# A decoder kernel whose float16 score operands are stacked another way: Q's halves are copied instead of K's

## The chip, the cores and the metric

One core of a Trainium2 chip runs the whole program. The metric is the device time of one execution in microseconds. Engines are called by their names or by the short forms of the profile: PE (TensorE), PEld (its weight loads), DVE (VectorE), ACT (ScalarE), POOL (GpSimd), SP (SyncE, which issues every DMA here).

## What is computed

Two decoder layers on x of shape (8, 128, 128), each with self-attention, cross-attention and a feed-forward part, and a layer norm behind every part. The change touches only the first self-attention, 16 heads of 64:

```python
xq = jnp.einsum('bsh,oh->bso', x, wq)      # and xk, xv likewise
xq = xq.reshape(bsz, N_HEADS, seqlen, HEAD_DIM)
scores = jnp.einsum('bhid,bhjd->bhij', xq, xk) * SCALE
scores = jax.nn.softmax(scores, axis=-1)
out = jnp.einsum('bhij,bhjd->bhid', scores, xv)
...
x = _layernorm(x + _L0_attn_ref(...), axis=-1)
```

Q and K are kept as a float16 high half and a float16 low half (the rest after rounding), so a score is the sum of four products: high and low of Q with high and low of K. The contraction is only 64 long, so two of these products fit into one matmul over 128 partitions.

## The kernel before

The eight batches are worked in four pairs (`p`, 0 to 3). For a pair, twelve projections `project(p, i)` write PSUM banks: i = 0 to 3 give K, 4 to 7 give Q, 8 to 11 give V. ACT empties a K or Q bank twice into the upper 64 partitions as float16 high parts (L883, two instructions per piece, counted in `qk_hi`), and DVE subtracts to get the low parts (`lower_parts`, L1076, two instructions per piece, counted in `qk_lo` for pair 0 and in `pj_free` later).

All buffers are slices of `arena`, two of each, by the parity of the pair. Before the change `QS` has Q high on partitions 0 to 63 and Q low on 64 to 127, `KA` has K high over K low, and `KB` has K low over K high. `KB` is made of `KA` by two DMAs (L328, L330), 512 KB each. QS with KA gives high by high plus low by low, QS with KB the two mixed products.

A quad `Q` is four heads; a pair has eight quads. `scores_q(Q)` (L547, L548) makes scores with queries on partitions, of which DVE takes row maxima (L1081). `scores_k(Q)` (L561 to L563) makes them again with keys on partitions and adds the negated maximum, ACT takes the exponential (L896), and `weigh` (L579) multiplies with V. V goes through DRAM: SP writes `v_piece` (L333) and reads it back in 16 DMAs per pair (L340).

The order on each engine is the order in which the program is written. A tick `t` of the main loop has `scores_k(t)`, `weigh(t - 1)`, `scores_q(t + 5)`, and the projections of the next pair by the table `PJ`: pieces 0 to 2 in the first tick of a pair, 3 to 5 in the second, 6 and 7 in the third, then one V projection a tick. So `scores_q` of the first quad of the next pair (quads 8, 16, 24) stands at the end of the fourth tick, behind V projection 8, `turn_max` (L591) and `turn_out` (L598). Quads 0 to 4 stand ahead of the loop, behind all twelve projections of pair 0. Parts of later layers fill the ticks by a plan (`TICKS`), which the change does not touch. On SP a pair has the two copies, the two V writes and the 16 V loads, in that order.

Of the kernel before, what the change touches and what calls it, by code (L numbers as in the profile page):

```python
# [14 lines left out]
P = 128  # L15
# [38 lines left out]
def decoder(nc, x_tok, x_T, ctx_T, wq0, wk0, wv0, wo0, xwq0, xbq0, xwk0, xbk0, xwv0, xbv0,  # L54
# [6 lines left out]
    with ExitStack() as ctx:  # L61
# [60 lines left out]
        def part(i, n=4096):  # L122
            return arena[:, i * n:(i + 1) * n]
# [1 line left out]
        def flat(x):  # L125
            return x.rearrange("p a b -> p (a b)")

        KA = [part(0), part(3)]
        KB = [part(1), part(4)]
        QS = [part(2), part(5)]  # L130

# [57 lines left out]
        def s(name):  # L191

            if name not in named:
                named[name] = sem(name)
            return named[name]
# [103 lines left out]
        @block.sync  # L299
        def _(sp):  # L300
            sp.dma_start(xT[:], x_T).then_inc(s("ld_x"), 16)
            for name, i, w in (("ld_wk", 0, wk0), ("ld_wq", 1, wq0), ("ld_wv", 2, wv0)):
                for j in range(2):
                    cols = slice(j * 512, (j + 1) * 512)
                    sp.dma_start(w0[:, i, cols], w[:, cols]).then_inc(s(name + str(j)), 16)
            sp.dma_start(wo[:], wo0).then_inc(s("ld_wo"), 16)
            sp.dma_start(xt[:], x_tok).then_inc(s("ld_wo"), 16)
            sp.dma_start(cT[:], ctx_T).then_inc(s("ld_ctx"), 16)
            for dst, src in ((wx0[:, 0, :], xwq0), (wx0[:, 1, :], xwk0), (wx0[:, 2, :], xwv0),
                             (bx0[:, 0:1], xbq0), (bx0[:, 1:2], xbk0),  # L310
                             (wx1[:, 0, :], xwq1), (wx1[:, 1, :], xwq1s), (wx1[:, 2, :], xwk1),
                             (wx1[:, 3, :], xwk1s), (wx1[:, 4, :], xwv1),
                             (rot_s[:], rot)):
                sp.dma_start(dst, src).then_inc(s("ld_ctx"), 16)
            sp.dma_start(wgu_s[:], wgu).then_inc(s("ld_late"), 16)
            sp.dma_start(wdn_s[:], wdn).then_inc(s("ld_late"), 16)
            for dst, src in ((bvx0[:], xbv0.partition_broadcast(P)), (wge_s[:], wge),
                             (bge_s[:], bge.partition_broadcast(P)),
                             (w1[:, 0:2, :], wqk1), (w1[:, 2, :], wv1), (b1[:], bqk1),
                             (bv1_s[:], bv1.partition_broadcast(P)), (wp1_s[:], wp1),  # L320
                             (bp1_s[:], bp1.partition_broadcast(P)), (decay_s[:], decay)):
                sp.dma_start(dst, src).then_inc(s("ld_mid"), 16)


            for p in range(NPAIR):
                b = p % 2
                sp.wait_ge(s("qk_hi"), 8 * p + 4)
                sp.dma_start(KB[b][64:P, :], KA[b][0:64, :]).then_inc(qk_in[b], 16)  # L328
                sp.wait_ge(*((pj_free[1], 6 * (p - 1) + 2) if p else (s("qk_lo"), 4)))
                sp.dma_start(KB[b][0:64, :], KA[b][64:P, :]).then_inc(qk_in[b], 16)  # L330
                for h in range(2):
                    sp.wait_ge(*((pj_free[1], 6 * (p - 1) + 5 + h) if p else (s("vn_in"), 2 * h + 2)))
                    sp.dma_start(v_piece[2 * p + h].rearrange("n (t c) d -> (n t) (c d)", t=8), v_half(h))\  # L333
                        .then_inc(s(f"v_out{h}"), 16)
                for h in range(2):
                    sp.wait_ge(s(f"v_out{h}"), 16 * (p + 1))
                    if p >= 2:
                        sp.wait_ge(s("pv_done"), QP * (p - 1))
                    for t in range(8):
                        sp.dma_start(V[t::8, b, h * H:(h + 1) * H, 0:DH0],  # L340
                                     v_piece[2 * p + h].rearrange("n (t c) d -> t c n d", t=8)[t])\
                            .then_inc(s(f"v_load{b}{h}"), 16)

            for h in MIDS:
                cols = slice(B0[h] * P, (B0[h] + N[h]) * P)
                for hi_or_lo, slot, src in (("kp_hi", 0, kph), ("kp_lo", 1, kpl)):
                    sp.wait_ge(s(hi_or_lo), h + 1)
                    sp.dma_start(k_piece[h][slot], src[:, cols]).then_inc(s("k_out"), 16)  # L350
                for hi_or_lo, slot, src in (("qp_hi", 0, qph), ("qp_hi", 2, qph), ("qp_lo", 1, qpl)):
                    sp.wait_ge(s(hi_or_lo), h + 1)
                    sp.dma_start(q_piece[h][slot], src[:, cols]).then_inc(s("q_out"), 16)
                sp.wait_ge(s(f"stack_zero{h}"), 1)
                sp.wait_ge(s("k_out"), 32 * (h + 1))
                for r in range(2):
                    sp.dma_start(rows(Kst[h], r), k_piece[h].rearrange("i (d n) t -> (i d) (n t)", d=DH1))\
                        .then_inc(s(f"stack_in{h}"), 16)
                sp.wait_ge(s("q_out"), 48 * (h + 1))
                for r in range(2):  # L360
                    sp.dma_start(rows(Qst[h], r), q_piece[h][r:r + 2].rearrange("i (d n) t -> (i d) (n t)", d=DH1))\
                        .then_inc(s(f"stack_in{h}"), 16)
            for b in range(NB):
                g = LATES[b >= B0[-1]]
                sp.wait_ge(*normalised(g, 2, b - B0[g]))
                sp.dma_start(out[b], xt[:, b, :]).then_inc(s("out_sem"), 16)
            sp.wait_ge(s("out_sem"), 16 * NB)
# [131 lines left out]
        def _(pe):  # L499
# [37 lines left out]
            def scores_q(Q):  # L537

                p, q = Q // QP, Q % QP
                if q == 0:  # L540
                    pe.wait_ge(qk_in[p % 2], 32 * (p // 2 + 1))
                    pe.wait_ge(*((pj_free[1], 6 * (p - 1) + 4) if p else (s("qk_lo"), 8)))
                if Q >= 2:
                    pe.wait_ge(s("max_done"), Q if Q > AHEAD - 1 else Q - 1)
                for h in range(4):
                    n, dst = 4 * q + h, bank(quad_bank(Q))[:, h * P:(h + 1) * P]
                    mm(dst, head(QS[p % 2], n), head(KB[p % 2], n), start=True, stop=False)  # L547
                    m = mm(dst, head(QS[p % 2], n), head(KA[p % 2], n), start=False, stop=True)  # L548
                m.then_inc(s("sq_done"), 1)

            def scores_k(Q):

                p, q, b = Q // QP, Q % QP, Q // 4
                if Q:
                    pe.wait_ge(s("exp_done"), Q)
                else:
                    pe.wait_ge(s("max_done"), 4)
                pe.wait_ge(s("turn_free"), z_max(b) + 1)
                for h in range(4):
                    n, dst = 4 * q + h, bank(3)[:, h * P:(h + 1) * P]  # L560
                    mm(dst, head(KB[p % 2], n), head(QS[p % 2], n), start=True, stop=False)  # L561
                    mm(dst, head(KA[p % 2], n), head(QS[p % 2], n), start=False, stop=False)  # L562
                    m = mm(dst, En[:, n % H, :], MR[:, b % 2, :], start=False, stop=True)  # L563
                m.then_inc(s("sk_done"), 1)

# [296 lines left out]
        def _(act):  # L862
# [11 lines left out]
            def empty_projection(p, i):  # L874
                at = projected_at(p, i)
                src = bank(at).rearrange("p (g n t) -> p g n t", g=2, t=8)
                act.wait_ge(s("proj_done"), NPROJ * p + i + 1)
                if i < 8:
                    if p >= 2:
                        act.wait_ge(s("sk_done"), QP * (p - 1))  # L880
                    dst = by_column((KA, QS)[i // 4][p % 2][0:64, :], i)
                    for a in range(2):
                        m = fn(dst[:, a], src[a * 64:(a + 1) * 64], ACT.Copy)  # L883
                    m.then_inc(s("qk_hi"), 1)
                else:
                    h = (i - 8) // 2
                    if p and i % 2 == 0:
                        act.wait_ge(s(f"v_out{h}"), 16 * p)
                    fn(v_half(h)[:, (i % 2) * 512:(i % 2) * 512 + 512], bank(at), ACT.Copy)\  # L889
                        .then_inc(s("vn_in") if p == 0 else pj_free[i % 2], 1)  # L890
# [151 lines left out]
        def _(dve):  # L1042
# [28 lines left out]
            def lower_parts(p, i):  # L1071
                src = bank(projected_at(p, i)).rearrange("p (g n t) -> p g n t", g=2, t=8)
                dve.wait_ge(s("qk_hi"), 8 * p + i + 1)
                upper, lower = (by_column((KA, QS)[i // 4][p % 2][x, :], i) for x in (slice(0, 64), slice(64, P)))
                for a in range(2):
                    m = tt(lower[:, a], src[a * 64:(a + 1) * 64], upper[:, a], ALU.subtract)  # L1076
                m.then_inc(s("qk_lo") if p == 0 else pj_free[i % 2], 1)
# [353 lines left out]
```

## Time and profile before

| | |
|---|---|
| median of 3 runs | 332.46 us (330.77 to 333.38) |
| the profiled execution | 330.77 us, its span 329.0 us |
| mean granted TensorE clock | 0.902 of full speed |
| busy | PE 250.3 us (76%), PEld 190.5 us (58%), DVE 216.4 us (66%), ACT 148.2 us (45%), POOL 67.0 us (20%) |
| DMA | 22.86 MB, 27679 packets |

Busy time is summed over stages that are bound by different engines. The first 165 us hold the attention of the four pairs, the rest the later layers of the last batches. Times below are counted from the start of the span.

### The profile page before, as it was taken

To read this page: it belongs to the slowest core of one execution; us is meant where nothing else is said; L and a number is where in the kernel's file an instruction comes from. 1 tells how busy PE (TensorE), PEld (TensorE's weight loads), DVE (VectorE), ACT (ScalarE), POOL (GpSimd) and SP (SyncE) were. 2 spreads that over 40 slices of the span, in tenths; PEclk is the share of its full clock that TensorE was granted. 3 is DMA by queue.
4 is the path that set the end of the run, shared out by engine and by line. 5 is a ranking of instruction groups with operands and counts; after the bars stand their busy time and mean duration, and the time that the engine had idled before them with its cause. 6 is when DMAs were issued, how large, how long until landed. Compare 5 with 4: busy or idle time off the path is not lost.

```text
span 329.0 us, 6840 instructions
## 1 busy us (share of the span) xinstructions
PE 250.3 (76%) x2655; PEld 190.5 (58%) x2658; DVE 216.4 (66%) x538; ACT 148.2 (45%) x274; POOL 67.0 (20%) x102
## 2 busy tenths in 40 slices
PE   0858688988999989799967899999886667652430
PEld 0836567878787878687845566666564434240110
DVE  3996995679657996865356656567476756354662
ACT  5864662275437736144422354543525552202651
POOL 8900000000011001171114681352020002021002
PEclk9989999999999999999978999999999995655555
DMA  7985541344133502436000620004000000000011
GB/s 235 388 224 165 121 102 66 115 96 114 66 106 88 130 3 85 130 103 100 2 1 0 134 26 2 0 18 90 0 3 2 1 2 0 0 0 1 0 32 32
DMA packets 27679, 22.86 MB, mean 69 GB/s; under 512 B 19136, under 2 KB 24256, under 8 KB 26944
## 3 DMA queue, kind: packets, MB, share of 16 engines
q1 hardware_dynamic: 27648, 22.43, 25.9%
q8 instruction: 21, 0.34, 0.4%
q14 instruction: 10, 0.08, 0.1%
HBM read 12.20 MB, written 6.03 MB: 55 GB/s over the span
## 4 chain that ended last, share of the span: by engine, by line
PE 48%; DVE 28%; ACT 11%; issue 7%; POOL 3%; DMA 1%; ACTq 0%; DVEq 0%; POOLq 0%
DVE arena L1076 7%; PE PS L506 4%; ACT arena L883 3%; PE PS L683 3%; PE PS L579 3%; PE PS L606 3%; ACT xt L906 3%; PE PS L705 2%; DVE rowmax L1081 2%; PE PS L598 2%; PE PS L547 2%; POOL rstd L433 2%; PE PS L689 2%; PE PS L532 2%; PE PS L688 2%
## 5 line engine op out<-in xcount | busy, mean ns | idle before, releaser
L431 POOL TENSOR_SCALAR shift<-mv 128x3 f32<-128x3 f32 (+2 forms) x15 | 3.6, 240 | 243.2 <-DVE mv L1138 243.2
L1076 DVE TENSOR_TENSOR arena<-PS,arena 64x512 f16<-64x512 f32 x64 | 44.1, 690 | 6.7 <-ACT arena L883 5.1
L883 ACT ACTIVATE arena<-PS 64x512 f16<-64x512 f32 x64 | 37.8, 591 | 19.2 <-PE PS L534 18.4
L532 PE MATMUL PS<-xh,w0l 128*128 128x256 f32 x64 | 21.7, 339 | 17.0 <-DVE w0l L1067 9.5
L962 ACT ACTIVATE PT<-PS 128x512 f32<-128x512 f32 x32 | 19.1, 595 | 34.2 <-PE PS L689 34.1
L906 ACT ACTIVATE xt<-res,shift,rstd 128x128 f32<-128x128 f32 x42 | 17.7, 483 | 32.6 <-POOL shift L434 32.5
L1211 DVE TENSOR_REDUCE rowmax<-PS 128x4 f32<-128x512 f32 x32 | 21.9, 688 | 13.5 <-PE PS L691 13.1
L896 ACT ACTIVATE PT<-PS 128x512 f32<-128x512 f32 x32 | 19.1, 597 | 16.0 <-PE PS L563 14.5
L532 PEld LDWEIGHTS PS<-xh,w0l 128*128 128x128 f32 x64 | 13.4, 209 | 19.4 <-DVE arena L1076 9.7
L579 PE MATMUL PS<-V,PT 128*64 128x68 f32 x512 | 22.2, 229 | 1.9 <-DVE On L1105 1.9
L561 PE MATMUL PS<-arena 128*128 128x128 f16 x128 | 23.3, 221 | 0.3 <-DVE MR L1088 0.3
L1081 DVE TENSOR_REDUCE rowmax<-PS 128x4 f32<-128x512 f32 x32 | 21.7, 684 | 2.1 <-PE PS L548 1.7
L562 PE MATMUL PS<-arena 128*128 128x128 f16 x128 | 23.1, 219 | 0.0
L563 PE MATMUL PS<-MR,En 128*128 128x128 f16 x128 | 23.1, 219 | 0.0
L579 PEld LDWEIGHTS PS<-V,PT 128*64 128x64 f32 x512 | 17.8, 136 | 6.8 <-issue 2.2
L889 ACT ACTIVATE VN<-PS 128x512 f32<-128x512 f32 x16 | 9.6, 597 | 25.4 <-PE PS L526 25.4
L533 PE MATMUL PS<-xl,w0h 128*128 128x256 f32 x64 | 19.2, 300 | 0.0
L534 PE MATMUL PS<-xh,w0h 128*128 128x256 f32 x64 | 19.1, 299 | 0.0
L547 PE MATMUL PS<-arena 128*128 128x128 f16 x128 | 17.8, 221 | 0.9 <-DVE rowmax L1081 0.9
L689 PE MATMUL PS<-MR,En 128*128 128x128 f16 x128 | 17.7, 219 | 0.0
L548 PE MATMUL PS<-arena 128*128 128x128 f16 x128 | 17.6, 219 | 0.0
L606 PE MATMUL PS<-wo,OT 128*128 128x128 f32 x128 | 16.6, 284 | 0.1
(206 smaller groups left out, 652.1 us busy)
## 6 DMA issues: line engine op xcount, KB each, us to landing
arena<-arena SPq DMA_DIRECT2D x8, 512.0 KB, 5.1
v_piece<-VN SPq DMA_DIRECT2D x8, 512.0 KB, 2.7
V<-v_piece SPq DMA_DIRECT2D x64, 64.0 KB, 2.5
arena<-k_piece SPq DMA_DIRECT2D x4, 192.0 KB, 4.4
arena<-q_piece SPq DMA_DIRECT2D x4, 192.0 KB, 6.3
q_piece<-VN SPq DMA_DIRECT2D x6, 96.0 KB, 1.7
xT<-x_T SPq DMA_DIRECT2D x1, 512.0 KB, 3.8
w<-wk SPq DMA_DIRECT2D x2, 256.0 KB, 4.6
```

What stands on the lines that cost most here:

```text
L532: mm(dst, w0l[:, w, g], xh[:, x], start=True, stop=False)
L547: mm(dst, head(QS[p % 2], n), head(KB[p % 2], n), start=True, stop=False)
L561: mm(dst, head(KB[p % 2], n), head(QS[p % 2], n), start=True, stop=False)
L562: mm(dst, head(KA[p % 2], n), head(QS[p % 2], n), start=False, stop=False)
L563: m = mm(dst, En[:, n % H, :], MR[:, b % 2, :], start=False, stop=True)
L579: m = mm(bank(4)[h * 64:h * 64 + 64, first:first + VN_COLS], PT[:, Q % SLOTS_PT, n * P + a * 64:n * P + a * 64 + 64], V[:, p % 2, 4 * q + ...
L606: m = mm(bank(5)[:, 0:P], OT[:, b % 2, g, :], wo[:, g, :], start=(g == 0), stop=(g == G - 1))
L689: m = mm(part_, En[:, n, :], MR[:, b % 2, :], start=False, stop=(h == 3))
L883: m = fn(dst[:, a], src[a * 64:(a + 1) * 64], ACT.Copy)
L906: fn(xt[:, b, :], res[:, b, :], ACT.Identity, bias=shift[:, b:b + 1], scale=rstd[:, b:b + 1]).then_inc(s(f"xn{g}"), 1)
L1076: m = tt(lower[:, a], src[a * 64:(a + 1) * 64], upper[:, a], ALU.subtract)
L1081: V_.reduce_max(rowmax[:, 4 * Q:4 * Q + 4], tok(bank(quad_bank(Q))), AX_X)\
```

## The change

`QS` and `KB` go. Q is held in two buffers, each with the same half twice: `QA` is Q high over Q high, `QB` Q low over Q low. K is held once, `KA`, K high over K low. QA with KA gives Q high with both halves of K, QB with KA gives Q low with both. ACT writes Q high to the upper partitions of `QA`, DVE writes Q low to the upper partitions of `QB`, and one DMA each copies the upper half of a buffer to its lower half. Both copies have the line L330 in the changed program. The first waits for `qk_hi` of all eight pieces (before: of four), the second for the eighth low piece (before: the fourth). PE's wait for the eighth low piece ahead of a pair's first quad goes; its wait for both copies (`qk_in`) stays.

```diff
-        KA = [part(0), part(3)]
-        KB = [part(1), part(4)]
-        QS = [part(2), part(5)]
+        QA = [part(0), part(3)]
+        QB = [part(1), part(4)]
+        KA = [part(2), part(5)]
...
-                sp.wait_ge(s("qk_hi"), 8 * p + 4)
-                sp.dma_start(KB[b][64:P, :], KA[b][0:64, :]).then_inc(qk_in[b], 16)
-                sp.wait_ge(*((pj_free[1], 6 * (p - 1) + 2) if p else (s("qk_lo"), 4)))
-                sp.dma_start(KB[b][0:64, :], KA[b][64:P, :]).then_inc(qk_in[b], 16)
+                lower = (pj_free[1], 6 * (p - 1) + 4) if p else (s("qk_lo"), 8)
+                for (split, count), dst in (((s("qk_hi"), 8 * p + 8), QA), (lower, QB)):
+                    sp.wait_ge(split, count)
+                    sp.dma_start(dst[b][64:P, :], dst[b][0:64, :]).then_inc(qk_in[b], 16)
...
                     pe.wait_ge(qk_in[p % 2], 32 * (p // 2 + 1))
-                    pe.wait_ge(*((pj_free[1], 6 * (p - 1) + 4) if p else (s("qk_lo"), 8)))
...
-                    mm(dst, head(QS[p % 2], n), head(KB[p % 2], n), start=True, stop=False)
-                    m = mm(dst, head(QS[p % 2], n), head(KA[p % 2], n), start=False, stop=True)
+                    mm(dst, head(QB[p % 2], n), head(KA[p % 2], n), start=True, stop=False)
+                    m = mm(dst, head(QA[p % 2], n), head(KA[p % 2], n), start=False, stop=True)
...
-                    mm(dst, head(KB[p % 2], n), head(QS[p % 2], n), start=True, stop=False)
-                    mm(dst, head(KA[p % 2], n), head(QS[p % 2], n), start=False, stop=False)
+                    mm(dst, head(KA[p % 2], n), head(QB[p % 2], n), start=True, stop=False)
+                    mm(dst, head(KA[p % 2], n), head(QA[p % 2], n), start=False, stop=False)
...
-                    dst = by_column((KA, QS)[i // 4][p % 2][0:64, :], i)
+                    dst = by_column((KA, QA)[i // 4][p % 2][0:64, :], i)
...
-                upper, lower = (by_column((KA, QS)[i // 4][p % 2][x, :], i) for x in (slice(0, 64), slice(64, P)))
+                upper = by_column((KA, QA)[i // 4][p % 2][0:64, :], i)
+                lower = by_column((KA[p % 2][64:P, :], QB[p % 2][0:64, :])[i // 4], i)
```

On SP, at pair 0, behind the last loads of weights, the difference between the two programs is this (`arena<-arena` is a copy, in brackets the semaphore it waits on; `vn_in` counts emptied V banks):

```order
 L322 DMA bp_s<-bp 128x128
 L322 DMA decay_s<-decay 128x128
-L328 DMA arena<-arena 64x4096 [waits qk_hi]
+L330 DMA arena<-arena 64x4096 [waits qk_hi]
 L330 DMA arena<-arena 64x4096 [waits qk_lo]
 L333 DMA v_piece<-VN 128x1024 [waits vn_in] x2
```

The places in the queue stay; what moved is the count at which each copy's semaphore lets it go, which such rows don't print.

On PE, at quad 8, the first of pair 1, before (`norm_done`, `turn_free` are signals of DVE):

```order
L579 MATMUL PS<-V,PT 64x68 [waits norm_done,v_load00,exp_done]
L579 MATMUL PS<-V,PT 64x68 x7
L598 MATMUL PS<-ident,On 128x128 [waits norm_done,turn_free]
L598 MATMUL PS<-ident,On 128x128 x3
L547 MATMUL PS<-arena 128x128 [waits max_done,pj_free1,qk_in1]
L548 MATMUL PS<-arena 128x128
```

and in the changed program, where lines behind the removed one have a number one lower:

```order
L578 MATMUL PS<-V,PT 64x68 [waits norm_done,v_load00,exp_done]
L578 MATMUL PS<-V,PT 64x68 x7
L597 MATMUL PS<-ident,On 128x128 [waits norm_done,turn_free]
L597 MATMUL PS<-ident,On 128x128 x3
L546 MATMUL PS<-arena 128x128 [waits max_done,qk_in1]
L547 MATMUL PS<-arena 128x128
```

Nothing changed place on PE; the wait on `pj_free1` is gone from the first matmul and the wait on the copies stays.

## Rows read from the trace of the kernel before

**Rows 1.** Page, part 4: the chain that ended last, by engine.

```profile
PE 48%; DVE 28%; ACT 11%; issue 7%; POOL 3%; DMA 1%; ACTq 0%; DVEq 0%; POOLq 0%
```

**Rows 2.** Waits of PE from 26 to 160 us: total, times, longest.

```profile
PE PS L532 <- DVE arena L1076: 7.5, 12, 1.7
PE PS L591 <- DVE rowmax L1081: 1.5, 1, 1.5
```

**Rows 3.** Page, part 6: DMA issues, KB each, median us to landing.

```profile
arena<-arena SPq DMA_DIRECT2D x8, 512.0 KB, 5.1
v_piece<-VN SPq DMA_DIRECT2D x8, 512.0 KB, 2.7
```

**Rows 4.** Line L328 alone, its issue at 39.06 us.

```profile
DMA to landing us min/median/max: 4.3/4.3/4.3
```

**Rows 5.** Line L330 alone, all four issues.

```profile
DMA to landing us min/median/max: 4.7/5.1/5.6
```

**Rows 6.** SP in order of time: start us, us, issues.

```profile
25.28 2.49 SPq L333 DMA_DIRECT2D v_piece<-VN  x2
27.95 11.07 SPq L340 DMA_DIRECT2D V<-v_piece  x16
39.06 0.61 SPq L328 DMA_DIRECT2D arena<-arena  x1
41.19 0.50 SPq L330 DMA_DIRECT2D arena<-arena  x1
```

**Rows 7.** DVE in order of time, last low pieces of pairs 0 to 3.

```profile
14.34 11.37 DVE L1076 TENSOR_TENSOR arena<-PS,arena 64x512 f16<-64x512 f32 x16
...
45.60 2.93 DVE L1076 TENSOR_TENSOR arena<-PS,arena 64x512 f16<-64x512 f32 x4
...
79.47 2.82 DVE L1076 TENSOR_TENSOR arena<-PS,arena 64x512 f16<-64x512 f32 x4
...
115.85 2.81 DVE L1076 TENSOR_TENSOR arena<-PS,arena 64x512 f16<-64x512 f32 x4
```

**Rows 8.** ACT in order of time, last high pieces of pairs 0 to 3.

```profile
11.11 9.91 ACT L883 ACTIVATE arena<-PS 64x512 f16<-64x512 f32 x16 [0.94 <-PE PS L534]
...
45.92 1.19 ACT L883 ACTIVATE arena<-PS 64x512 f16<-64x512 f32 x2 [0.33 <-PE PS L534]
...
79.19 1.19 ACT L883 ACTIVATE arena<-PS 64x512 f16<-64x512 f32 x2 [0.23 <-PE PS L534]
...
114.85 1.19 ACT L883 ACTIVATE arena<-PS 64x512 f16<-64x512 f32 x2
```

**Rows 9.** PE in order of time, first matmul of quads 0, 8, 16, 24.

```profile
26.63 0.23 PE L547 MATMUL PS<-arena 128*128 128x128 f16 x1
...
51.66 0.22 PE L547 MATMUL PS<-arena 128*128 128x128 f16 x1
...
85.34 0.22 PE L547 MATMUL PS<-arena 128*128 128x128 f16 x1
...
122.19 0.22 PE L547 MATMUL PS<-arena 128*128 128x128 f16 x1
```

**Rows 10.** The chain in order of time, right behind quad 8.

```profile
52.27 0.28 PE PS L524
```

**Rows 11.** DVE in order of time, in the tick behind quad 8.

```profile
54.38 0.18 DVE L1104 RECIPROCAL rec<-PS 128x4 f32<-128x4 f32 x1 [1.23 <-PE PS L579]
```

**Rows 12.** PE in order of time, first matmuls behind its two idle stretches.

```profile
21.58 0.47 PE L524 MATMUL PS<-w0l,xh 128*128 128x512 f32 x1 [3.56 <-DVE arena L1076]
...
169.47 0.86 PE L617 MATMUL PS<-ident,xt 128*128 128x128 f32 x2 [2.54 <-ACT xt L906]
```

**Rows 13.** Stretches of PE: us, busy us, granted clock, DMA share, GB/s.

```profile
22.00:22.50 0.50, 0.50 (x3) 0.64 1.03 229
...
25.50:26.00 0.50, 0.50 (x3) 0.94 0.00 0
...
169.00:175.00 6.00, 5.47 (x24) 0.50 0.00 0
```

## The prediction

> **What bounds the kernel now.** I read the chain of waits first, by engine: TensorE holds 48% of it, VectorE 28%, ScalarE 11%, DMA 1% [rows 1]. So no transfer ends late today, and a change that touches only the start times of two copies per pair can give nothing back; it can only cost. Then I read who TensorE waits for between 26 and 160 us, the stretch in which these copies are used. The list has eight entries, all on VectorE or ScalarE and none on a DMA. The longest is the projection waiting for L1076 to empty a bank (7.5 us in 12 pieces) [rows 2]. The waits on `qk_in` that stand ahead of quads 0, 8, 16 and 24 therefore cost nothing now, and the question is how much slack they have. For that the reader needs three times per pair: when L883 and L1076 finish the pieces that a copy reads, how long a copy takes to land, and when TensorE comes to the quad.
>
> **How long a copy takes.** The eight 512 KB copies of `arena` take 5.1 us in the median, the equally large writes of `v_piece` 2.7 us [rows 3]. The copy that had the rings nearly to itself (the one issued at 39.06) landed in 4.3 us [rows 4]. The second copies took 4.7 to 5.6 us [rows 5]. In pair 1 they were issued 2.1 us apart [rows 6], so the second landed at least 2.1 + 4.7 = 6.8 us after the first was issued. I use two rules from this: alone 4.3 us from the issue; behind the other copy 6.9 us from the issue of the first, whichever is later.
>
> The Trainium skill ("DMA: Bandwidth & Descriptors", section Anatomy of one DMA) gives about 2.0 us plus bytes over 436 GB/s, which is an estimate of 3.2 us for 512 KB; the rows disagree, 4.3 us being the least seen for such a copy. The Trainium skill ("SBUF — State Buffer", Door 1: The DMA port swizzle) has partitions 0 to 63 reach only half of the 16 ports, which would double the data part to an estimate of 4.4 us in all, and by that the trace agrees. By the first figure the four stalls below would come to 2.3 + 0.1 + 0.2 + 0 us, by the second they stay as I work them out.
>
> **What moves.** Number and shape of the matmuls, weight loads, activations and VectorE pieces stay: 8 matmuls per quad in `scores_q`, 12 in `scores_k`, 64 activations of L883 and 64 pieces of L1076. I put the swap of stationary and moving operands at 0; a gain is excluded, because both orders load a stationary tile for every matmul. L1076 writes partitions 0 to 63 for Q instead of 64 to 127, same form, 0 (no row shows a price by partition; bound 0 to a few hundredths of a microsecond each, 32 pieces, which I leave to the range).
>
> What matters is what the copies wait for. Before, both read K, the first four pieces of a pair. Now both read Q, the last four, and the second copy starts only after the eighth piece of L1076, which is the very instruction that TensorE's second wait stood for. Landing time that used to run under pieces 4 to 7 now comes behind them.
>
> Pair 0. L1076 runs its 16 instructions from 14.34 for 11.37 us, so the eighth piece ends at 25.71 [rows 7]. The Q-high copy can go at 21.02, after L883 [rows 8], and is down before. The Q-low copy is issued at 25.75; alone it lands at 30.05, and the V write issued half a microsecond behind it may press on it, so I take 4.6 us: 30.35 (4.3 to 5.6 us: 30.05 to 31.35). TensorE comes to quad 0 at 26.63 [rows 9]. Stall 3.7 us (3.4 to 4.7).
> On SP the two V writes and the 16 loads from `v_piece` are queued behind the copy. The first V write was issued at 25.28 and becomes 26.3, the loads follow from 27.95 to 39.02 [rows 6] and shift by about as much as TensorE does. SP's wait moves past nothing else.
>
> Pair 1. L1076 ends at 45.60 + 2.93 = 48.53 [rows 7], L883 at 45.92 + 1.19 = 47.11 [rows 8]. The first copy is issued at 47.15, the second at 48.57. Landing: the later of 48.57 + 4.3 = 52.9 and 47.15 + 6.9 = 54.05. TensorE comes to quad 8 at 51.66 [rows 9]. Stall 2.4 us (1.2 to 3.2: alone 4.3 us, or 2.1 + 5.6 = 7.7 us behind the first issue).
> Pair 2. L1076 ends at 82.29, L883 at 80.38; landing at the later of 86.6 and 87.3; quad 16 at 85.34: stall 2.0 us (1.3 to 2.8).
> Pair 3. L1076 ends at 118.66, L883 at 116.04; landing by either rule at 123.0, and I take 123.2, a little more, since both meet; quad 24 at 122.19: stall 1.0 us (0.8 to 2.1) [rows 7 to 9].
>
> Does such a stall reach the end? TensorE's queue is in order, so behind quad 8 stand the V projection, `scores_k` of quad 4, `weigh`. Everything that VectorE and ScalarE do next needs one of these. The chain behind quad 8 is TensorE itself, starting with L524 at 52.27 [rows 10], and VectorE sits idle 1.23 us there for L579 [rows 11]: it is already the one that waits, and has nothing to catch up with. So the stalls pass through in full: 3.7 + 2.4 + 2.0 + 1.0 = 9.1 us.
>
> **The clock.** TensorE was idle 3.56 us before 21.58 and 2.54 us before 169.47 [rows 12]. The granted clock went to 0.64 at 22.0 to 22.5, then stood at half (1.2 GHz) and was back at 0.94 from 25.5 on; the second time it stood at half through 169 to 175 [rows 13]. It held through the 1.5 us idle before L591 [rows 2]. The new gap before quad 0 is 3.7 us, as long as the first of these, so I expect a fall to 1.2 GHz there, of about the length of the first, 3.4 us. At half speed such a stretch returns at most 1.7 us of work if TensorE is what all wait for; the length of the second fall, some 6.5 us, would make it 3.3 us. Some of the work right behind quad 0 is VectorE's maxima and does not slow down, so I take 1.5 us, a little below 1.7, with bounds 0 and 3.3.
>
> **Sum.** 9.1 + 1.5 = 10.6 us. The profiled execution took 330.77 us (span 329.0), so the changed kernel would take 341.4; against the median of the runs, 332.46, it would be 343.1. The profiled one is the fastest of three, so I put 342.5.
>
> **Rivals.**
> Clock holds: the stall before quad 0 does not trip it, and only the 9.1 us remain: 339.9 to 341.6. For it: the gap lies between two dense stretches. Against: the first of the two falls [rows 12, 13]. Chance 0.25.
> More falls: in pair 1 TensorE has already idled 1.5 us before L591 [rows 2], then works 1.5 us and idles 2.4 us more. If the clock falls there and in pair 2, each time 3.4 us at half speed in a stretch where TensorE is the bound, 1.7 us each: 344.8 to 346.5, with pair 3 up to 348. Against: a gap of 1.5 us did nothing alone. Chance 0.17.
> Pair stalls given back: TensorE waits 7.5 us in all for L1076 in the projection ticks; if VectorE could run ahead during the stalls, the 5.4 us of pairs 1 to 3 would vanish and 5.2 remain: 336.0 to 337.7. Against: VectorE's pieces need the very projections that stall. Chance 0.08.
> Not slower: the copies land like the V writes of the same size, 2.7 us [rows 3]. Place: the landing of the Q-low copy. Pair 1 then lands at 51.3, ahead of 51.66, pairs 2 and 3 likewise; only pair 0 keeps 28.45 - 26.63 = 1.8 us, too short for the clock: 332.6 to 334.3, within 1%. It decides below 51.66 - 48.57 = 3.1 us of landing, and no copy was under 4.3. For it: the Q-low copy of pair 0 finds idle rings. By the 2.0 us plus bytes of the Trainium skill ("DMA: Bandwidth & Descriptors", Anatomy of one DMA) it would be nearly this case (an estimate of 2.6 us lost). Chance 0.05.
> That the change does not do what it says is excluded by the order of SP and of TensorE: the copies wait on `qk_hi` and on the last piece, quads 0 and 8 on `qk_in`.
>
> **How the numbers follow.** Main forecast (stalls and one fall) 0.44, clock holds 0.25, more falls 0.17, given back 0.08, not slower 0.05, something that makes it faster 0.01. The range 338 to 347.5 holds the first two and most of the third, with the bounds of landing times (stalls 6.7 to 12.8 us together, rarely all at one end); it leaves out about 2 in 10. 1% (3.3 us) is about what a measurement of this kernel can tell from no change: faster by more than that 0.01, within it 0.06, slower 0.93.
>
> **What would show it.** In the changed kernel: TensorE's list of waits gets a DMA entry for the first matmul of `scores_q`, four pieces, about 3.7, 2.4, 2.0 and 1.0 us, 9 us in all; the chain shows `arena` copies; the granted clock is half for some 3 us after quad 0 starts near 30.4; L1076, L883 and the matmuls keep their durations; V loads are not waited for. I would be wrong if the copies land in under 4 us, if TensorE reaches quads 8, 16 and 24 later than reckoned for another reason, or if the stalls are there and the end does not move.

## The result and the profile of the changed kernel

| | before | changed |
|---|---|---|
| median of 4 runs each | 332.45 us (330.77 to 333.38) | 343.01 us (341.83 to 344.07) |
| ratio, 95% interval | | 1.0341 (1.0301 to 1.0381) |
| span of the profiled execution | 329.0 us | 342.6 us |
| mean granted TensorE clock in it | 0.902 | 0.881 |

The changed kernel is 3.4% slower, 10.6 us by the medians. The two profiled executions lie further apart, 13.6 us: the profiled one of before is the fastest of its runs, that of the changed kernel took 344.39 us, more than its median. The record of the result holds ten executions of the changed kernel in all, 341.83 to 344.76 us, with a median of 343.84.

The chain that ended last, from part 4 of the changed kernel's page, by engine and by line, answers to [rows 1]:

```profile
PE 46%; DVE 25%; ACT 12%; DMA 7%; issue 6%; POOL 3%; ACTq 0%; DVEq 0%; POOLq 0%
DVE arena L1076 7%; DMA arena<-arena 6%; PE PS L506 4%; ACT arena L882 4%; PE PS L682 3%; PE PS L578 3%; PE PS L605 3%; ACT xt L905 3%; PE PS L546 2%; PE PS L704 2%; PE PS L547 2%; POOL rstd L433 2%; PE PS L532 2%; PE PS L688 2%; PE PS L687 2%
```

DMA has gone from 1% of the chain to 7%, and 6% of it is the copies. What TensorE waited for between 26 and 175 us (total, times, longest) answers to [rows 2]:

```profile
PE PS L546 <- DMA arena<-arena: 8.0, 4, 3.7
PE PS L532 <- DVE arena L1076: 7.0, 11, 1.7
PE PS L590 <- DVE rowmax L1081: 1.6, 1, 1.6
```

The first line is new, the other two are the old ones. Its four pieces stand ahead of quads 0, 8, 16 and 24. TensorE in order of time, the idle time in brackets, against [rows 9]:

```profile
30.67 0.27 PE L546 MATMUL PS<-arena 128*128 128x128 f16 x1 [3.69 <-DMA arena<-arena]
...
59.76 0.25 PE L546 MATMUL PS<-arena 128*128 128x128 f16 x1 [2.00 <-DMA arena<-arena]
...
96.82 0.23 PE L546 MATMUL PS<-arena 128*128 128x128 f16 x1 [1.72 <-DMA arena<-arena]
...
135.80 0.23 PE L546 MATMUL PS<-arena 128*128 128x128 f16 x1 [0.56 <-DMA arena<-arena]
```

3.69 + 2.00 + 1.72 + 0.56 = 7.97 us. The four quads start 4.04, 8.10, 11.48 and 13.61 us later than before; 13.61 us is the whole difference of the spans, so in sum nothing is added or given back behind quad 24. 8.0 us of it are waits; the other 5.6 us must be work that took longer: 0.35 us up to quad 0, then 2.06, 1.66 and 1.57 us between one quad of the four and the next. Windows of TensorE (us, busy us, granted clock, DMA share, GB/s) show which, against [rows 13]:

```profile
29.00:30.00 1.00, 0.00 (x0) 0.56 0.88 152
35.00:36.00 1.00, 1.00 (x8) 0.53 0.21 44
46.00:47.00 1.00, 0.57 (x4) 0.59 0.00 0
60.00:61.00 1.00, 1.00 (x9) 0.50 0.00 0
61.00:62.00 1.00, 1.00 (x4) 0.50 0.00 0
98.00:99.00 1.00, 1.00 (x6) 0.50 0.06 16
```

The granted clock over the whole span, in 40 slices of 8.2 and 8.6 us, from part 2 of the two pages, before and then changed:

```profile
PEclk9989999999999999999978999999999995655555
PEclk9986989899989999999996999999999996655555
```

Up to 169 us the kernel before has half clock at 22 to 26 us alone. The changed one has that stretch too, and four more: behind quad 0 (29 to 36), at 46 to 50, behind quad 8 (59 to 64) and behind quad 16 (97 to 101). VectorE and ScalarE are as they were: L1076 keeps its mean (688 ns, it was 690), ScalarE's L882 too (591 ns in both). The copies land as fast or faster than before, the V writes in 2.9 us instead of 2.7, which answers to [rows 3]:

```profile
L1076 DVE TENSOR_TENSOR arena<-PS,arena 64x512 f16<-64x512 f32 x64 | 44.0, 688 | 7.4 <-ACT arena L882 5.9
...
arena<-arena SPq DMA_DIRECT2D x8, 512.0 KB, 4.2
v_piece<-VN SPq DMA_DIRECT2D x8, 512.0 KB, 2.9
```

SP in order of time answers to [rows 6]; the loads from `v_piece` start 3.9 us later, and nobody waits for them:

```profile
21.27 5.15 SPq L330 DMA_DIRECT2D arena<-arena  x2
26.47 2.51 SPq L333 DMA_DIRECT2D v_piece<-VN  x2
31.86 11.01 SPq L340 DMA_DIRECT2D V<-v_piece  x16
```

### The profile page after: what moved, and what is told of

It reads as the page before. It is cut to its first block, busy times and chain, and to the rows that moved or that the text cites. A ratio compares the mean times of both kernels' runs of the same rounds, so it can differ in the third digit from the quotient of the medians.

```text
span 342.6 us, 6843 instructions
## 1 busy us (share of the span) xinstructions
PE 258.0 (75%) x2658; PEld 196.1 (57%) x2658; DVE 216.6 (63%) x538; ACT 148.1 (43%) x274; POOL 67.2 (20%) x102
## 4 chain that ended last, share of the span: by engine, by line
PE 46%; DVE 25%; ACT 12%; DMA 7%; issue 6%; POOL 3%; ACTq 0%; DVEq 0%; POOLq 0%
DVE arena L1076 7%; DMA arena<-arena 6%; PE PS L506 4%; ACT arena L882 4%; PE PS L682 3%; PE PS L578 3%; PE PS L605 3%; ACT xt L905 3%; PE PS L546 2%; PE PS L704 2%; PE PS L547 2%; POOL rstd L433 2%; PE PS L532 2%; PE PS L688 2%; PE PS L687 2%
## 5 line engine op out<-in xcount | busy, mean ns | idle before, releaser
L1076 DVE TENSOR_TENSOR arena<-PS,arena 64x512 f16<-64x512 f32 x64 | 44.0, 688 | 7.4 <-ACT arena L882 5.9
L882 ACT ACTIVATE arena<-PS 64x512 f16<-64x512 f32 x64 | 37.8, 591 | 24.9 <-PE PS L534 24.2
L532 PE MATMUL PS<-xh,w0l 128*128 128x256 f32 x64 | 22.4, 350 | 16.7 <-DVE w0l L1066 9.7
L546 PE MATMUL PS<-arena 128*128 128x128 f16 x128 | 20.3, 239 | 8.4 <-DMA arena<-arena 8.0
L560 PE MATMUL PS<-arena 128*128 128x128 f16 x128 | 24.4, 227 | 0.2 <-DVE MR L1088 0.2
L561 PE MATMUL PS<-arena 128*128 128x128 f16 x128 | 24.2, 225 | 0.0
L562 PE MATMUL PS<-MR,En 128*128 128x128 f16 x128 | 24.1, 225 | 0.0
L547 PE MATMUL PS<-arena 128*128 128x128 f16 x128 | 20.3, 239 | 0.0
L546 PEld LDWEIGHTS PS<-arena 128*128 128x128 f16 x128 | 13.2, 107 | 11.0 <-DMA arena<-arena 5.0
L688 PE MATMUL PS<-MR,En 128*128 128x128 f16 x128 | 17.7, 219 | 0.0
```

The costliest lines, as they stand in the source:

```text
L532: mm(dst, w0l[:, w, g], xh[:, x], start=True, stop=False)
L546: mm(dst, head(QB[p % 2], n), head(KA[p % 2], n), start=True, stop=False)
L547: m = mm(dst, head(QA[p % 2], n), head(KA[p % 2], n), start=False, stop=True)
L560: mm(dst, head(KA[p % 2], n), head(QB[p % 2], n), start=True, stop=False)
L561: mm(dst, head(KA[p % 2], n), head(QA[p % 2], n), start=False, stop=False)
L688: m = mm(part_, En[:, n, :], MR[:, b % 2, :], start=False, stop=(h == 3))
```

## The experiments

Theory: the whole loss is the place of the copies in time, as stalls of TensorE and as the half-clock stretches that follow them. Rivals: the other operands of the matmuls or the other partitions cost something; the stalls of the pairs are given back; the half-clock stretches cost nothing that others wait for.

Ratios are against the kernel before, run beside each, with 95% intervals.

**The changed layout with early copies.** Edit to the changed kernel, with the loads of the two weights swapped and the pair `(KA, QA)` turned in `empty_projection` and `lower_parts`:

```diff
-                lower = (pj_free[1], 6 * (p - 1) + 4) if p else (s("qk_lo"), 8)
-                for (split, count), dst in (((s("qk_hi"), 8 * p + 8), QA), (lower, QB)):
+                lower = (pj_free[1], 6 * (p - 1) + 2) if p else (s("qk_lo"), 4)
+                for (split, count), dst in (((s("qk_hi"), 8 * p + 4), QA), (lower, QB)):
...
                     pe.wait_ge(qk_in[p % 2], 32 * (p // 2 + 1))
+                    pe.wait_ge(*((pj_free[1], 6 * (p - 1) + 4) if p else (s("qk_lo"), 8)))
```

> The changed kernel with its layout (QA, QB, KA) and its matmul operands kept, but Q is projected first (pieces 0 to 3) and K second, the loads of the two weights swapped to match, and the two copies wait for the first four pieces as K's copies did before. Theory (the landing of the copies behind the last low piece makes TensorE wait, and nothing else in the change costs): the DMA entry for the first matmul of scores_q vanishes, the granted clock has no extra falls in the attention, and the time is that of the kernel before, 331 to 334 us. Rival (the other operands of the matmuls, or VectorE writing Q low to the upper half of the partitions, cost something by themselves): slower than before by up to the part that the stalls do not cover, some 2 to 5 us, 335 to 338 us.

Measured: 331.3 us, ratio 0.9968 (0.9938 to 0.9999). Part 5 of its page has the two groups that would show a price of the layout (busy, mean ns, idle before):

```profile
L1077 DVE TENSOR_TENSOR arena<-PS,arena 64x512 f16<-64x512 f32 x64 | 44.0, 688 | 6.9 <-ACT arena L883 5.7
...
L561 PE MATMUL PS<-arena 128*128 128x128 f16 x128 | 23.3, 221 | 0.1
```

688 and 221 ns are the numbers of the kernel before to 2 ns. L547, in `scores_q`, has a mean of 227 ns against 221; in this execution the half clock behind the first gap lasts to 29 us, over quad 0, and the first matmul of quad 8 takes 0.22 us in both. Layout and operands cost nothing that this measurement can tell; the rival falls. That the interval ends just below 1 is no gain that a measurement of this kernel can tell from nothing.

**The old layout with late copies.** Edit to the kernel before:

```diff
-                sp.wait_ge(s("qk_hi"), 8 * p + 4)
+                sp.wait_ge(s("qk_hi"), 8 * p + 8)
                 sp.dma_start(KB[b][64:P, :], KA[b][0:64, :]).then_inc(qk_in[b], 16)
-                sp.wait_ge(*((pj_free[1], 6 * (p - 1) + 2) if p else (s("qk_lo"), 4)))
+                sp.wait_ge(*((pj_free[1], 6 * (p - 1) + 4) if p else (s("qk_lo"), 8)))
```

> The kernel before with its layout, its K copies held back: the first waits for all eight high pieces, the second for the eighth low piece. Theory: the same stalls as in the changed kernel, 3.7, 2.0, 1.7 and 0.6 us, and the same extra clock falls, so 341.5 to 344.5 us. Rival (layout costs too): clearly below the changed kernel, 336 to 340 us.

Measured: 344.1 us, ratio 1.0362 (1.0316 to 1.0408), the changed kernel's within the intervals. TensorE waits 3.64, 2.12, 1.71 and 0.70 us ahead of the four quads (for the first the profile names no releaser). Two counts reproduce the loss, in a layout that the change did not touch.

**One part of it at a time.** The same edit for pair 0 alone (`8 * p + (4 if p else 8)`, and `qk_lo` 8), and for pairs 1 to 3 alone.

> The kernel before, its K copies held back for pair 0 alone. Theory: one stall of 3.7 us plus one clock fall that lasts some 6.5 us instead of 3.4 and costs about 2 us: 5 to 7 us over the kernel before, 337.5 to 339.5 us. If the stall were given back later by engines that have slack: under 335 us.

> The kernel before, its K copies held back for pairs 1 to 3 and early for pair 0. Theory: stalls of 2.0, 1.7 and 0.6 us pass through, with a clock fall behind one or two of them worth 1.5 us each: 5 to 7 us over the kernel before, 337 to 339.5 us, and with pair 0 alone the two excesses add up to that of all four held back. If pair stalls are given back: under 334 us.

Measured: pair 0 alone 336.9 us, ratio 1.0136 (1.0086 to 1.0185), 4.4 us over and below what was expected; pairs 1 to 3 alone 340.7 us, ratio 1.0256 (1.0214 to 1.0299), 8.2 us over and above what was expected. With pair 0 alone the half clock behind quad 0 lasted from 31 to 34 us in the profiled execution, and not some 6.5 us. Together 12.6 us against 11.7 for all four held back. So neither part is given back. With pair 0 early the wait ahead of quad 8 is the same:

```profile
55.64 0.29 PE L547 MATMUL PS<-arena 128*128 128x128 f16 x1 [2.11 <-DMA arena<-arena]
...
92.60 0.23 PE L547 MATMUL PS<-arena 128*128 128x128 f16 x1 [1.71 <-DMA arena<-arena]
```

From quad 8 to quad 16 that is 36.96 us against 33.68 in the kernel before [rows 9]: 3.28 us more, of which 1.71 are the wait. The other 1.6 us are work at half clock behind quad 8, where TensorE is busy all the time:

```profile
57.00:58.00 1.00, 1.00 (x5) 0.50 0.00 0
```

**The gaps filled.** To take the half-clock stretches away and leave the stalls, matmuls that nobody reads were put ahead of the wait for the copies in the changed kernel:

```diff
                 if q == 0:
+                    if p:
+                        pe.wait_ge(pj_free[1], 6 * (p - 1) + 4)
+                    for _ in range((14, 8, 7, 2)[p]):
+                        mm(bank(1), w0h[:, 0, 0:P], xh[:, 0:512], start=True, stop=True)
                     pe.wait_ge(qk_in[p % 2], 32 * (p // 2 + 1))
```

> The changed kernel, with matmuls that nobody reads put on TensorE ahead of its wait for the copies: 14 of 512 columns ahead of quad 0, 8, 7 and 2 ahead of quads 8, 16 and 24, at about 0.24 us each, written to an empty bank. They fill the time of the stalls and should end before the copies land. Theory (stalls 8 us, and the clock falls they bring another 3 to 5 us): the stalls stay, the clock falls at 29, 60 and 97 us go, 339.5 to 341.5 us. Rival (the falls are no consequence of the stalls, or cost nothing that others wait for): 342.5 us or more, as the changed kernel.

Measured: 341.7 us, between the two ranges, ratio 1.0318 (1.0264 to 1.0372). Its interval overlaps that of the changed kernel, which had run beside other runs of before, so this did not decide. Both were run again side by side:

> The changed kernel once more, beside the two that follow on the same chip: 342 to 345 us. Its gaps behind quad 0 make the reference for the price of the clock.

> The changed kernel with matmuls that nobody reads in its four gaps, once more, now beside the changed kernel itself. If the clock falls that follow the stalls cost what the distances between quads say (5 us in the two profiled executions), it is 2 to 5 us below after_again; if they cost nothing, within 1 us of it.

Measured: the changed kernel 345.2 us, ratio 1.0404 (1.0357 to 1.0451), filled 340.7 us, ratio 1.0259 (1.0208 to 1.0310): 4.4 us less, at more work. Windows of the filled kernel, then of the changed one beside it:

```profile
29.00:30.00 1.00, 0.98 (x5) 1.00 0.30 111
...
60.00:61.00 1.00, 1.00 (x18) 1.00 0.58 238
...
97.00:98.00 1.00, 1.00 (x24) 1.00 0.12 45
```

```profile
29.00:30.00 1.00, 0.00 (x0) 0.50 0.40 152
...
60.00:61.00 1.00, 1.00 (x7) 0.50 0.00 0
...
97.00:98.00 1.00, 1.00 (x4) 0.50 0.07 16
```

In the filled one quads 0, 8, 16 and 24 start at 30.36, 57.55, 93.00 and 130.87 us, in the changed one beside it at 30.36, 59.45, 96.34 and 135.54: distances of 27.19, 35.45 and 37.87 us against 29.09, 36.89 and 39.20. What is left over the kernel before (25.03, 33.68, 36.85) is 2.2, 1.8 and 1.0 us, about the stalls; the falls had cost 1.9, 1.4 and 1.3 us on top. The rival "cost nothing" falls. Two things belong beside these numbers. The spans of this pair differ by 3.0 us (342.6 and 339.6), so 1.7 us of the lead at quad 24 is lost again behind it. And the 1.9 us are not all the fall behind quad 0: the changed kernel also has a stretch of half clock at 45 to 49 us, which no wait for a copy precedes, and the filled one has none. The first execution of the filled kernel had that stretch and no fall behind quad 0:

```profile
30.07 0.23 PE L550 MATMUL PS<-arena 128*128 128x128 f16 x1
...
57.94 0.23 PE L550 MATMUL PS<-arena 128*128 128x128 f16 x1 [0.16 <-DMA arena<-arena]
```

```profile
45.00:46.00 1.00, 1.00 (x6) 0.50 0.03 8
```

That is 27.87 us from quad 0 to quad 8 against 27.19, so this stretch costs about 0.7 us, and the fall behind quad 0 about 1.2 of the 1.9.

**Smaller copies.** If the landing time is what TensorE waits for, a smaller first piece must help. Edit to the changed kernel, with `qk_in` made four semaphores per buffer:

```diff
-                    sp.dma_start(dst[b][64:P, :], dst[b][0:64, :]).then_inc(qk_in[b], 16)
+                    for c in range(4):
+                        cols = slice(1024 * c, 1024 * (c + 1))
+                        sp.dma_start(dst[b][64:P, cols], dst[b][0:64, cols]).then_inc(qk_in[b][c], 16)
...
-                if q == 0:
-                    pe.wait_ge(qk_in[p % 2], 32 * (p // 2 + 1))
+                if q % 2 == 0:
+                    pe.wait_ge(qk_in[p % 2][q // 2], 32 * (p // 2 + 1))
```

> The changed kernel, each copy cut into four of 128 KB (1024 columns, two quads each) with a semaphore for each quarter, so that the first quad of a pair needs only the first quarter. Theory (a copy's landing time is a fixed part of about 2 us plus a part that grows with its bytes, 2.3 us for 512 KB): the first quarter of Q low lands about 2.6 us after its issue when the rings are free, and behind what is left of the Q-high quarters otherwise. The stall ahead of quad 0 falls from 3.7 to about 1.9 us, those of quads 8, 16 and 24 from 2.0, 1.7 and 0.6 to 1.5 us or less; 336 to 340 us. Rival (landing is all fixed, or the smaller pieces take as long together): 342 us or more.

Measured: 333.6 us, ratio 1.0046 (1.0023 to 1.0068), better than expected: 0.5% over the kernel before. Its copies' landing time and the one wait that is left ahead of a first quad, quad 0's:

```profile
DMA to landing us min/median/max: 2.2/2.3/2.6
...
28.15 0.22 PE L548 MATMUL PS<-arena 128*128 128x128 f16 x1 [0.56 <-DMA arena<-arena]
```

I had reckoned that the quarters would queue behind one another. They don't: 384 KB more cost some 2.0 us of landing (4.2 against 2.2), so by an estimate from these two a quarter moves in about 0.7 us, and SP needs about 0.6 us to issue one. The first Q-low quarter of pair 0 lands 2.2 us after its issue at 25.9, and TensorE comes to quad 0 at 27.6 here.

**A version below both.** The price of half clock pointed to the end of the kernel, where it is at half in both (the last slices of the two clock lines under the result). To the kernel before, in gaps that no copy makes, the same kind of matmul was added in 8 places: 14 ahead of V projection 8, 10 ahead of the transposes at 169 us, the rest behind 240 us, as here:

```diff
                 if i == 11:
+                    if g == 4:
+                        fill(bank(7), 512, 30)
                     pe.wait_ge(s("x5q"), g - 2)
```

> The kernel before with its layout and copies, and matmuls that nobody reads in gaps of TensorE that no copy makes: 14 ahead of V projection 8, 10 ahead of the transposes at 169 us, and some behind 260 us, where the granted clock is at half. If half-clock matmuls stand on the chain there, as they do behind quads 0, 8 and 16, the time falls by 2 to 6 us, to 326 to 330 us, below both kernels. If the fill delays real work by as much as it gains, 331 to 334 us.

> The kernel before with only the fill behind 240 us, without the 14 matmuls ahead of V projection 8 and the 10 ahead of the transposes at 169 us. If the gain of keep_busy comes from the last batches, where eight wide matmuls run at half clock on the chain, it stays at 328 to 330 us; if it came from the two earlier gaps, 331 to 333 us.

Measured: keep_busy 328.7 us, ratio 0.9926 (0.9896 to 0.9955), mean clock 0.952 in its profiled execution; with the part behind 240 us alone 330.4 us, just above the range expected, beside a kernel before at 332.8, ratio 0.9910 (0.9878 to 0.9942). The gain is at the end; the two earlier fills add nothing that these intervals can tell. The wide matmuls of the last batches in the kernel before, then in keep_busy:

```profile
282.96 2.02 PE L768 MATMUL PS<-xT,wx 128*128 128x512 f32 x2
284.78 1.92 PE L769 MATMUL PS<-xT,wx 128*128 128x512 f32 x2
```

```profile
285.21 1.08 PE L780 MATMUL PS<-xT,wx 128*128 128x512 f32 x2
286.12 1.02 PE L781 MATMUL PS<-xT,wx 128*128 128x512 f32 x2
```

The kernel before is beaten by under 1%, about the least that this kernel's measurement can tell; the changed kernel, run beside keep_busy, by 16.4 us (345.2 against 328.7).

## Why the prediction came out as it did

The time was inside the range and 0.5 us from the forecast, by a sum with one term too large and one much too small. The closeness is partly luck: 10.6 us is what the medians of four differ by, but the profiled executions, on which the terms can be read, differ by 13.6, and over all ten executions of the changed kernel it is 11.4.

**What the copies wait for, and that TensorE then waits for them**: shown. Early copies in the changed layout bring the old time, late copies in the old layout the new one.

**The stalls**, forecast 3.7, 2.4, 2.0 and 1.0 (9.1 us), measured 3.69, 2.00, 1.72 and 0.56 (8.0 us). Quad 0's came out as forecast: the copy was issued at 25.94 and took the 4.6 us that I had put, and its landing and TensorE's arrival were both some 0.3 us later than I had them. The others were too large by 0.3 to 0.4 us each. A second copy landed 6.6 us after the first one's issue in pair 1 (53.07 to 59.7) and 6.7 in pair 2, where I used 6.9; a copy with free rings took 4.1 to 4.2 us instead of 4.3, and in pair 3 the second one was such a copy (4.2 us).

The figure of the Trainium skill ("DMA: Bandwidth & Descriptors", Anatomy of one DMA), 2.0 us plus bytes over 436 GB/s, which is stated there for DMAs of the gpsimd path while SP issues these, would be an estimate of 2.3 us for the quarters of 128 KB, and by that the trace agrees (2.2 to 2.6); for 512 KB it is an estimate of 3.2 us against 4.1 to 5.2 measured, and there the measurement decides.

**That they pass through in full**: shown for both parts (4.4 and 8.2 us), and by the equal stretch behind quad 24. The rival "given back", 0.08, is out. The rival "not slower", 0.05, needed a landing under 3.1 us; with whole copies it did not come, and split_copies shows that its mechanism is real: with a landing of 2.2 to 2.6 us three of the four waits are gone.

**The clock**: this term was much too small. I had one fall, behind quad 0, of 3.4 us and worth 1.5 us. The step that failed is the one that took the 1.5 us idle ahead of L591 as proof that short gaps do nothing, and gave "more falls" only 0.17. In the profiled execution the clock also fell behind quads 8 and 16, and work there took 1.66 and 1.57 us longer, beyond the waits. The fall behind quad 0 lasted near 7 us, twice what I had said, but its price was nearly right: of the 2.06 us up to quad 8 some 0.7 are the stretch at 46 to 50 us, for which I had no term, and about 1.4 are left (1.2 by the filled pair). With 0.35 us ahead of quad 0, which stay unexplained, that is 5.6 us; the pair run side by side gives 4.4 us by medians. What happened is the rival "more falls" on top of smaller stalls. Its time, 344.8 to 346.5, holds the second set of runs (345.2) and lies just above the profiled execution (344.39), but not the median of the first (343.01), for which 8.0 + 4.4 = 12.4 us over 332.45 would be 1.8 us too much. The rival "clock holds", 0.25, is out: the clock fell at quad 0 in all four profiled executions that had the wait there unfilled. Why the two sets of the same kernel lie 2 us apart (1.3 us with all ten executions of the first) stays open; the granted clock differs between executions (0.880 to 0.890 in the first set, 0.875 to 0.880 in the second).

**What I said would show it**: the DMA entry of about 9 us (8.0), the copies in the chain (6%), unchanged L1076, no wait for V. The half clock was to last some 3 us behind quad 0; it began at 29 us, within the wait, and lasted near 7.

## What to carry to other kernels

When a copy is moved behind the last producer of its data, its whole landing time stands in the queue of the engine that needs it, once per round; take the time of landing from the same kind of copy in the trace, and look whether a smaller first piece would do. Then price what the gap does to TensorE's clock as a term of its own: here half as much again as the gaps themselves. What shows it is the distance between the same two instructions before and after, less the wait.

## What the runs showed that I had not expected

The clock fell behind gaps of 2.0 to 2.1 and of 1.7 us in all four profiled executions that had them unfilled, though 1.5 us ahead of L591 had held it before: in the changed kernel 1.64 us idle ahead of L590, 1.5 us of work, 2.00 us idle, and half clock from 60 us on. Another stretch of half clock, between 41 and 50 us, has no wait for a copy ahead of it. It is in eight of the twelve profiled executions, keep_busy among them, and not in that of the kernel before; it costs about 0.7 us here too (from quad 0 to quad 8 it is 25.72 us in keep_busy against 25.03). What decides whether it comes was not tried.

A V write issued 0.5 us behind a copy landed in 5.4 us instead of 2.6. And matmuls that nobody reads made the kernel before faster by 0.7 to 0.9%.
